# A LoRA feed-forward kernel: x 0 to x 3 and up loaded whole, W in parts of 2, 2, 4, 2, 4 and 2 chunks

## The edit

x 0 to x 3 are loaded whole (4 MB, one transfer, rows of 32 KB instead of 16 KB); the DRAM layout of x and y is made contiguous per sample, while the later samples still move in halves. up is one transfer instead of two. W is cut in parts of 2, 2, 4, 2, 4 and 2 chunks, and its ring grows from 8 to 10 chunks, the last five of which lie on down and Wq. x 0's first products move from behind chunk 3 to behind chunk 6, its last from behind chunk 5 to behind chunk 8.

```diff
+W_PARTS = ((0, 2), (2, 4), (4, 8), (8, 10), (10, 14), (14, 16))
...
-    RING = 8
+    WHOLE = 4
+    RING = 10
...
-        W_PLACE = (0, 1, 2, 3, 0, 2, 1, 3)
-        GQ_FIRST = (0, 0, 4, 10)
-        W_FIRST = (None, None, None, None, 0, 2, 1, 3)
+        W_PLACE = (0, 1, 2, 3, 4, 5, 6, 7, 8, 9, 0, 1, 2, 3, 4, 5)
+        W_GQ = (0, 0, 10, 16, 0, 0)
+        W_FREE = (0, 0, 0, 0, 4, 6)
+        W_BEGIN = {first: i for i, (first, _) in enumerate(W_PARTS)}
...
-            def load_w(n):
-                if W_FIRST[n] is not None:
-                    sp.wait_ge(w_used, (W_FIRST[n] + 1) * WN)
-                elif GQ_FIRST[n]:
-                    sp.wait_ge(gq_used, GQ_FIRST[n])
-                at = W_PLACE[n] * WN
-                sp.dma_start(w_ring[:, at:at + WN, :].rearrange("p n m -> p (n m)"),
-                             w_main[n, :, :, :].rearrange("p n m -> p (n m)")).then_inc(w_in[n], 16)
+            def load_w(i):
+                first, end = W_PARTS[i]
+                if W_GQ[i]:
+                    sp.wait_ge(gq_used, W_GQ[i])
+                if W_FREE[i]:
+                    sp.wait_ge(w_used, W_FREE[i])
+                at = W_PLACE[first]
+                sp.dma_start(w_ring[:, at:at + end - first, :].rearrange("p n m -> p (n m)"),
+                             w_main[P * first * O:P * end * O].rearrange("(p m) -> p m", p=P)).then_inc(w_in[i], 16)
...
-            def load_up(i):
-                ks = slice(i * KE // 2, (i + 1) * KE // 2)
-                sp.dma_start(up_sb[:, ks, :].rearrange("p k m -> p (k m)"),
-                             up[:, ks, :].rearrange("p k m -> p (k m)")).then_inc(up_in[i], 16)
+            def load_whole_x(b):
+                sp.dma_start(chunks(b, 0, C), x[b, :, :, :].rearrange("p c t -> p (c t)")).then_inc(x_whole[b], 16)
+
+            def load_up():
+                sp.dma_start(up_sb[:, :, :].rearrange("p k m -> p (k m)"),
+                             up[:, :, :].rearrange("p k m -> p (k m)")).then_inc(up_in, 16)
...
             load_w(0)
             load_w(1)
             sp.dma_start(b_all, b_tab.rearrange("p a m -> p (a m)")).then_inc(b_in, 16)
-            load_x(0, 0)
             load_w(2)
-            load_x(0, 1)
+            load_whole_x(0)
             load_w(3)
             load_w(4)
-            load_up(0)
+            load_up()
             load_w(5)
-            load_w(6)
-            load_up(1)
-            load_w(7)
             sp.wait_ge(b_picked, NB)
-            load_x(1, 0)
-            load_x(1, 1)
-            sp.wait_ge(gq_used, C)
+            load_whole_x(1)
+            sp.wait_ge(w_used, 10)
             load_x(4, 0)
-            for n, b, h in ((4, 2, 0), (6, 2, 1), (5, 3, 0), (7, 3, 1)):
-                sp.wait_ge(w_used, (n + 1) * WN)
-                load_x(b, h)
+            sp.wait_ge(w_used, 14)
+            load_whole_x(2)
+            sp.wait_ge(w_used, C)
+            load_whole_x(3)
...
-                if q % HQ == 0:
-                    n = b * XH + q // HQ
-                    pe.wait_ge(x_in[n % HALVES], (n // HALVES + 1) * 16)
+                if b < WHOLE:
+                    if q == 0:
+                        pe.wait_ge(x_whole[b], 16)
+                elif q % HQ == 0:
+                    pe.wait_ge(x_in[(b * XH + q // HQ) % HALVES], 16)
...
-            w_chunk(2)
-            w_chunk(3)
+            for n in range(2, 7):
+                w_chunk(n)
             bx(0, 0)
             bx(0, 1)
-            w_chunk(4)
-            w_chunk(5)
+            w_chunk(7)
+            w_chunk(8)
             bx(0, 2)
             bx(0, 3)
-            w_chunk(6)
+            w_chunk(9)
             add_quarters(0)
-            w_chunk(7)
+            w_chunk(10)
             pe.wait_ge(ka_copied, 1)
             scores(0)
-            for n in range(8, 12):
-                w_chunk(n)
-            pe.wait_ge(up_in[0], 16)
+            w_chunk(11)
+            pe.wait_ge(up_in, 16)
             delta(0, 0, True, False)
...
-        "x": x.reshape(NB, S, XH, C // XH, P).transpose(0, 2, 4, 3, 1),
+        "x": x.reshape(NB, S, C, P).transpose(0, 3, 2, 1),
...
-        "w_main": by_quadrant(W.T).reshape(C // 2, 2, P, D).transpose(0, 2, 1, 3),
+        "w_main": np.concatenate([w_rows[:, first:end].reshape(-1) for first, end in W_PARTS]),
```

More of the change, by code:

```diff
@@ L12 @@
 TILE = 32
+W_PARTS = ((0, 2), (2, 4), (4, 8), (8, 10), (10, 14), (14, 16))
 def lora_ffn(nc, x, ids, head, b_tab, w_gq, w_main, up, y):
-    NB, XH, _, HC, S = x.shape
-    C = XH * HC
+    NB, _, C, S = x.shape
+    XH = 2
+    HC = C // XH
     AW = C * P
@@ L24, in lora_ffn @@
     HW = head.shape[1]
-    WP, _, WN, O = w_main.shape
+    O = up.shape[2]
     GP, _, GN, GW = w_gq.shape
@@ L37, in lora_ffn @@
     SCORE_SCALE = 1.0 / (S * float(K) ** 0.5)
-    assert NA * R == P and E == 2 * KE and O == OJ * S and XC == OJ and K == P and GP * GN == C and WP * WN == C
+    assert NA * R == P and E == 2 * KE and O == OJ * S and XC == OJ and K == P and GP * GN == C
     assert C * GW <= (2 * C + 1) * S
@@ L94, in lora_ffn @@
         gq_in = [sem(f"gq_in{i}") for i in range(GP)]
-        w_in = [sem(f"w_in{n}") for n in range(WP)]
+        w_in = [sem(f"w_in{n}") for n in range(len(W_PARTS))]
+        x_whole = [sem(f"x_whole{i}") for i in range(WHOLE)]
         x_in = [sem(f"x_in{i}") for i in range(HALVES)]
@@ L100, in lora_ffn @@
         b_picked = sem("b_picked")
-        up_in = [sem(f"up_in{i}") for i in range(2)]
+        up_in = sem("up_in")
         ones_set = sem("ones_set")
@@ L144, in half_in_dram @@
         def half_in_dram(t, b, h, first=0, end=HC):
-            return t[b, h, :, first:end, :].rearrange("p c t -> p (c t)")
+            return t[b, :, h * HC + first:h * HC + end, :].rearrange("p c t -> p (c t)")
         @block.sync
@@ L213, in w_chunk @@
             def w_chunk(n):
-                if n % WN == 0:
-                    pe.wait_ge(w_in[n // WN], 16)
-                at = W_PLACE[n // WN] * WN + n % WN
+                if n in W_BEGIN:
+                    pe.wait_ge(w_in[W_BEGIN[n]], 16)
+                at = W_PLACE[n]
                 for j in range(OJ):
@@ L334, in _ @@
             w_chunk(13)
-            pe.wait_ge(up_in[1], 16)
             delta(0, 2, False, False)
@@ L529 @@
     C = D // P
-    XH = 2
     E, _, RE = down.shape
@@ L547 @@
     id_bits = np.broadcast_to(ids.astype(np.int32).reshape(1, NB), (P, NB)).copy().view(np.float32)
+    w_rows = by_quadrant(W.T).reshape(C, P, D).transpose(1, 0, 2)
     arrays = {
-        "x": x.reshape(NB, S, XH, C // XH, P).transpose(0, 2, 4, 3, 1),
+        "x": x.reshape(NB, S, C, P).transpose(0, 3, 2, 1),
         "ids": ids.reshape(1, NB),
@@ L568 @@
     y = r.results[0]["out_y"]
-    return y.transpose(0, 4, 1, 3, 2).reshape(NB, S, D)
+    return y.transpose(0, 3, 2, 1).reshape(NB, S, D)
```

## The computation

```python
c    = einsum('bor,bir,bsi->bso', A[ids], B[ids], x)      # rank 16
base = einsum('bsi,oi->bso', c, W)                        # W is 2048 x 2048
q    = einsum('bi,ki->bk', c.mean(axis=1), Wq)
co   = softmax(einsum('bk,ek->be', q, keys) / sqrt(K))
delta = einsum('be,bsi,eir,ero->bso', co, c, down, up)
y    = x + base + delta
```

## The kernel as it stood

| what | value |
|---|---|
| median of 3 runs | 230.08 us (229.82 to 230.14) |
| the profiled execution's own time | 229.79 us |
| its span | 228.0 us |
| granted TensorE clock, mean | 0.934 of full |
| busy: PE / DVE / ACT | 206.6 / 85.0 / 24.7 us |
| bytes moved | 95.65 MB, mean 420 GB/s |
| loads of x, and stores of y | 16 each, 2048 KB each |
| loads of W (before): 8; of up: 2 | 2048 KB each |
| loads of down and Wq together: 4 | 1280 KB each |
| loads of head, and of the table of B: 1 each | 1104.5 KB, 1024 KB |
| TensorE's waits for x / for down and Wq | 2.5 us / 2.1 us, one wait each |

### One profiled run, no edit

One profiled execution on the slowest core, in us unless ns is written; L12 is line 12 of the kernel. 1 busy time (PEld: TensorE's weight loads), 2 busy tenths in 40 slices (PEclk: granted clock), 3 DMA queues, 4 the chain that ended last, 5 costly groups with the idle time before them and its releaser, 6 DMA issues.

```text
span 228.0 us, 2487 instructions
## 1 busy us (share of the span) xinstructions
PE 206.6 (91%) x1088; PEld 74.0 (32%) x1088; DVE 85.0 (37%) x106; ACT 24.7 (11%) x62; POOL 3.0 (1%) x12
## 2 busy tenths in 40 slices
PE   7699999999999999999999999999599998987900
PEld 3255556343444333323232232332122322222200
DVE  2000010000010000249498494975841866654910
ACT  2000010001100000222130211302101300111000
POOL 0000040000000000000000000000000000000000
PEclk9979999999999999999999999999859999799555
DMA  6999999999999999999999999999999999999995
GB/s 245 428 429 436 418 441 420 428 434 423 431 434 417 434 428 423 431 428 420 434 434 417 443 427 423 437 420 437 431 420 436 428 428 437 417 437 431 425 443 230
DMA packets 6922, 95.65 MB, mean 420 GB/s; under 512 B 768, under 2 KB 768, under 8 KB 768
## 3 DMA queue, kind: packets, MB, share of 16 engines
q1 hardware_dynamic: 4608, 61.95, 64.1%
q10 hardware_dynamic: 2304, 33.56, 34.5%
HBM read 61.95 MB, written 33.55 MB: 419 GB/s over the span
## 4 chain that ended last, share of the span: by engine, by line
PE 63%; DMA 21%; DVE 11%; ACT 1%; issue 0%; SPq 0%
PE y_ps L218 25%; DVE xs L463 10%; PE bx_ps L255 9%; DMA out_y<-xs 9%; PE m_ps L286 8%; DMA xs<-in_x 8%; PE y_ps L301 8%; PE y_ps L210 7%; DMA xs<-in_w_gq 3%; PE m_ps L277 2%; PE y_ps L211 2%; PE bx_ps L262 1%; PE y_ps L239 1%; ACT m_sb L413 1%; DVE g_scaled L453 0%
## 5 line engine op out<-in xcount | busy, mean ns | idle before, releaser
L463 DVE TENSOR_TENSOR xs<-y_ps,xs 128x1024 f32<-128x1024 f32 x64 | 75.1, 1219 | 40.7 <-PE y_ps L301 40.5
L218 PE MATMUL y_ps<-xs,head_sb 128*128 128x512 f32 x128 | 57.5, 598 | 0.0
L301 PE MATMUL y_ps<-xr,m_sb 16*128 16x512 f32 x256 | 45.8, 678 | 2.4 <-ACT m_sb L413 1.4
L255 PE MATMUL bx_ps<-xs,b_sb 128*32 128x512 f32 x256 | 34.2, 637 | 2.5 <-DMA xs<-in_x 2.5
L218 PEld LDWEIGHTS y_ps<-xs,head_sb 128*128 128x128 f32 x128 | 23.5, 190 | 30.9 <-issue 30.9
L286 PE MATMUL m_ps<-up_sb,g_scaled 128*16 128x512 f32 x256 | 30.2, 604 | 0.2 <-DVE g_scaled L453 0.2
L301 PEld LDWEIGHTS y_ps<-xr,m_sb 16*128 16x128 f32 x256 | 14.6, 192 | 28.9 <-DVE xs L463 12.6
L210 PE MATMUL y_ps<-xs,head_sb 128*128 128x512 f32 x32 | 18.0, 646 | 2.1 <-DMA xs<-in_w_gq 2.1
L255 PEld LDWEIGHTS bx_ps<-xs,b_sb 128*32 128x32 f32 x256 | 6.9, 113 | 25.3 <-issue 25.3
L286 PEld LDWEIGHTS m_ps<-up_sb,g_scaled 128*16 128x16 f32 x256 | 7.1, 99 | 22.4 <-issue 21.2
L490 DVE COPY p_sb<-y_ps 128x512 f32<-128x512 f32 x2 | 1.4, 691 | 30.1 <-PE y_ps L218 30.1
(11 more groups left out here) (34 smaller groups left out, 41.6 us busy)
## 6 DMA issues: line engine op xcount, KB each, us to landing
xs<-in_x SPq DMA_DIRECT2D x16, 2048.0 KB, 20.2
out_y<-xs ACTq DMA_DIRECT2D x16, 2048.0 KB, 21.0
xs<-in_w_main SPq DMA_DIRECT2D x8, 2048.0 KB, 20.0
xs<-in_w_gq SPq DMA_DIRECT2D x4, 1280.0 KB, 11.7
up_sb<-in_up SPq DMA_DIRECT2D x2, 2048.0 KB, 23.0
head_sb<-in_head SPq DMA_DIRECT2D x1, 1104.5 KB, 5.1
xs<-in_b_tab SPq DMA_DIRECT2D x1, 1024.0 KB, 26.2
```

The source lines that it names most:

```text
L218: mm = nc.tensor.matmul(y_ps[:, j * S:(j + 1) * S], a_sb[:, n, :], w_ring[:, at, j * S:(j + 1) * S], start=(n == 0), stop=(n == C - 1))
L255: mm = nc.tensor.matmul(bx_ps[at:at + TILE, :], b_sb[:, b, c * R:c * R + TILE], chunks(b, c), start=(c < 4), stop=(c >= C - 4))
L301: mm = nc.tensor.matmul(y_ps[:, bank * S:(bank + 1) * S], m_sb[rows, b % 2, i * P:(i + 1) * P], xr[rows, b % 2, :], start=True, stop=True)
L463: nc.vector.tensor_tensor(at, y_ps[:, pair:pair + 2 * S], at, ALU.add).then_inc(y_added, 1)
```

## On the chip

New time over old: 0.9986, so close to no change.

The changed kernel takes 229.72 us (median of 16 runs, 229.27 to 230.04) against 229.98 us for the kernel before (16 runs beside them). The ratio is 0.9986, 95% interval 0.9979 to 0.9992: faster by 0.14%, 0.3 us, and clear of noise. All ratios are of means, and they leave out executions that lie more than 1.5% above the fastest of their kernel. The profiled execution took 229.60 us, with a span of 227.8 us.

A forecast was written before the change was run, and what follows sets the result against it. The prediction took the transfers, not TensorE, to bound the kernel. Fewer rows were to save 0.7 us, all reaching the end: 230.1 - 0.7 = 229.4 us, range 227.5 to 231.3 us.

The forecast's parts named there:

- The transfers bound the kernel, not TensorE: Whole kernel: all 16 DMA engines are busy in each stretch read before 218 us, at 427 to 434 GB/s.
- No transfer runs dry at the new waits on W: Load queue: by the load order it still holds work when each new wait on W opens; no time lost.
- a quarter of that bound: Transfers: with 6,144 rows cut to 5,248, about a quarter of the 2.6 us upper bound is saved, 0.7 us.
- the likeliest band of the chances: Whole kernel's time: faster by over 0.2%, chance 0.46.
- the band given 0.28: Whole kernel's time: within 0.2% of the kernel before, chance 0.28.
- All of the gain reaches the end: End of the kernel: the whole 0.7 us shortens the time, since the transfers are saturated.
- What the bound was made of: Load queue against store queue: 8% more rows per MB, 0.65% dearer; if rows alone, 14.6% fewer save 2.6 us.
- A stretch of 10 KB rows runs at 429 GB/s and one of 16 KB rows at 427: First stretch against later ones: the rates price a row at nothing, against the upper bound of 2.6 us.
- The way to slower: x 2 lands about 103 us, x 3 at 113 or later; TensorE waiting 1 to 2 us gives 231.5 us.

## Afterwards

### Why the prediction was right in direction and too large in size

The main cause of the measured 0.3 us: the transfers set the end, and 896 fewer rows (a row is the contiguous piece that a transfer moves for one partition) shorten the load queue's busy time by 0.58 us, from 146.11 to 145.53 us by the trace's records. With the 32 KB rows cut in two and order, ring and transfers of the change kept, the busy time is 146.05 us again and the kernel takes 230.01 us, ratio 0.9999 to the kernel before. With W and up in rows of 4 KB and of 8 KB, 4,224 and 1,664 rows more at a time when no store runs, it took 2.1 and 0.76 us longer than the changed kernel, clear of noise.

- *The transfers bound the kernel, not TensorE.* Right. With 2.6 us more of TensorE's work before the stores the kernel stayed at 229.77 us; with 2.10 MB of W left out it fell by 3.6 us, of the 4.9 us that these bytes take at 428 GB/s. In the changed kernel the last adds end 1.6 us earlier than before and the span is 0.2 us shorter.
- *No transfer runs dry at the new waits on W.* Right: the DMA share is 1.00 to 1.01 in the changed kernel's stretches of 75 to 90, 90 to 100 and 100 to 115 us, where x 2 and x 3 wait for used chunks of W. With each row counted over its own time, it is 1.002 to 1.006 in all stretches from 20 to 115 us, which takes in the waits of W's own parts.
- *A row costs something between nothing and what would explain the whole difference of the two queues per MB, and a quarter of that bound is 0.7 us.* This is the term that was mis-sized, and nothing but choice stood behind the quarter; the time came near the forecast partly by luck, as a term of this kind is small beside 230 us. 0.7 us is 12.5 ns a row on 16 engines; the change shows 0.32 us x 16 / 896 = 5.7 ns (3.3 to 8.6 by its interval), and W and up in rows of 4 and 8 KB show 7.9 and 7.3 ns. So the gain was forecast about twice too large, and the likeliest band of the chances (faster by over 0.2%, 0.46) was not the one that came; the time, 0.14% down, lies in the band given 0.28.
- *All of the gain reaches the end.* Not quite. In the two profiled executions the row times of all queues fell by 0.54 us. Of this 0.16 us is overlap that went with the rows: neighbouring records of an engine overlap by about 3 ns, which from 7 to 218 us comes to 1.10 us before and to 0.94 us after. Another 0.16 us is the finish: from an engine's last completion signal to the last of all 16 passed 1.20 us in the mean before and 1.36 us after, which may be scatter (1.05 to 1.56 us in five other runs). The 0.22 us that are left agree with a span that is 0.2 us shorter.
- *What the bound was made of.* The load queue was 0.65% dearer per MB than the store queue, 0.95 us of its 146.1 us. In the trace's records of single rows, 16 KB take 614 ns in the load queue and 613 ns in the store queue, so the rate of like rows is nearly the same. Half of the difference is the first transfer: its 128 rows of 8.8 KB take 396 ns in the mean but 337 ns in the median, (396 - 337) ns x 128 / 16 = 0.5 us of start-up, which is no price of a row.
- *A stretch of 10 KB rows runs at 429 GB/s and one of 16 KB rows at 427, which prices a row at nothing.* Wrong as a reading: at 7.5 ns a row, on rows of 385 ns and 614 ns, the two would differ by about 0.7%, 3 GB/s, while stretches of 16 KB rows alone already ran at 426 to 431 GB/s.
- *The way to slower, whole x 2 and x 3 landing late for TensorE.* It did not come: TensorE waited for neither, and 0.5 us for x in all, in place of 2.5 us. x 2 landed at 104.9 us and was used from 106.9 us; of this margin of 2.0 us TensorE's own late start in that execution gave 1.7 us, so it was near. x 3 landed at 117.0 us and was used from 120.9 us. With all rows of 16 KB x 3 landed at 120.4 us and did come 1.3 us late, and the time was still only that of the kernel before; a delay of 2.6 us by added products was absorbed as well.

### What to carry to other kernels

When all DMA engines are busy from start to end, price a change of layout in rows: rows saved x the price of a row / 16 engines. At the 7.5 ns that fit this kernel that is 0.4 us for 896 rows, where 0.3 us was measured. Order and ring depth brought nothing that could be seen here, where no wait for a buffer emptied the queue. Take the price of a row from the records of single rows of several sizes, less their overlap, not from rates of stretches, and take start-up out before two queues are compared. Before rows are shortened or lengthened in one queue, look at what the other queue carries at the time, since the row's length also sets the share that each gets: 4 KB rows beside 16 KB rows got a fifth of the bytes here.

### What the runs showed of the hardware

Means of the trace's records of single rows, in load transfers:

| row | kernel | records | mean ns | ns per KB |
|---|---|---|---|---|
| 4 KB | W and up in 4 KB rows | 5,120 | 164 | 40.9 |
| 8 KB | W and up in 8 KB rows | 2,688 | 314 | 39.2 |
| 16 KB | before | 3,328 | 614 | 38.4 |
| 32 KB | changed | 896 | 1219 | 38.1 |

Between 4 and 32 KB these records fit a fixed part of 10 to 14 ns a row (8 x 163.7 - 1218.6 = 91 ns over 7 more rows, 13 ns each) on a rate that does not change; the end of the kernel feels 6 to 8 ns of it. Neighbouring records of an engine overlap by 3 to 4 ns: with each row counted over its own time, the share of the engines is 1.003 in stretches of mostly 32 KB rows, 1.005 with 16 KB, 1.012 with 8 KB and 1.025 with 4 KB. That explains most of the difference. The Trainium skill, DMA: Bandwidth & Descriptors, section Measured (HBM→SBUF, 128 partitions, SWDGE, issued from GpSimd), reads about 10.5 ns per packet off the floor of a 4 KB transfer. The fixed part here is of like size, but it belongs to rows of 4 KB and more that SyncE issued, so no run here shows that the two are the same price.

With loads of x in 4 KB rows beside stores in 16 KB rows, the two queues began 80 rows each in the 4 us from 142 us, and stores landed in 10.8 us instead of 19.7. The Trainium skill, DMA: Bandwidth & Descriptors, section Queues, rings and completion order, states that an engine takes turns between its queues by packets. The equal numbers of rows agree with turns of one row each; the records do not say which engine moved a row, so the order on one engine is not shown. The cost, 13.6 us by the ratio against the kernel before, was the largest effect of any run here, and it moved no byte more.
